# Expert rows accumulated into a DRAM tensor of token rows, and discarded 512-column products ahead of eight scan output banks

**Profiler page.** How to read it: one execution, slowest core, us unless ns; L and a number is a source line. 1 busy time by engine, 2 the same in 40 slices (tenths; PEclk the granted TensorE clock), 3 DMA queues, 4 the chain that set the end, 5 groups by cost and what they waited for, 6 DMA issues and landing times.

```text
span 802.6 us, 13999 instructions
## 1 busy us (share of the span) xinstructions
PE 678.2 (84%) x3863; PEld 543.1 (68%) x3864; DVE 432.3 (54%) x1243; ACT 242.4 (30%) x473; POOL 279.9 (35%) x203
## 2 busy tenths in 40 slices
PE   6999879999957887843399999999999999999910
PEld 2566658887535665633288888888888888888810
DVE  3666673365435686797354454554445454455526
ACT  3444431111124844314032423223332323222204
POOL 7000010000102255766920272716463173710036
PEclk9998875599996977875599999999999999999965
DMA  9000017000210000412340004040414104000054
GB/s 288 14 0 2 0 49 162 1 0 1 112 46 1 1 2 0 178 57 90 120 185 27 26 26 183 26 183 26 183 33 183 33 27 183 26 28 27 26 181 146
DMA packets 33524, 57.88 MB, mean 72 GB/s; under 512 B 13328, under 2 KB 28432, under 8 KB 32208
## 3 DMA queue, kind: packets, MB, share of 16 engines
q1 hardware_dynamic: 24368, 42.88, 15.6%
q0 software_dynamic: 3360, 9.25, 3.2%
q10 hardware_dynamic: 5760, 5.33, 2.4%
HBM read 44.90 MB, written 12.54 MB: 72 GB/s over the span
## 4 chain that ended last, share of the span: by engine, by line
PE 70%; DVE 13%; POOL 6%; ACT 4%; issue 3%; DMA 2%; POOLq 0%; DVEq 0%; SPq 0%; ACTq 0%
PE bank L1944 25%; PE bank L1964 12%; PE bank L1634 6%; PE bank L1754 4%; PE bank L1954 4%; PE bank L1739 3%; POOL experts_w L760 3%; PE bank L1742 2%; PE bank L1644 2%; PE bank L1863 1%; DVE small L1205 1%; PE bank L1774 1%; PE bank L1824 1%; POOL small L647 1%; PE bank L1930 1%
## 5 line engine op out<-in xcount | busy, mean ns | idle before, releaser
L1944 PE MATMUL bank<-experts_w,experts_x 128*128 x912 | 231.1, 402 | 3.0 <-POOL experts_w L760 1.5
L1944 PEld LDWEIGHTS bank<-experts_w,experts_x 128*128 128x128 f32 x912 | 167.3, 190 | 39.3 <-issue 4.2
L1563 DVE TENSOR_TENSOR region<-region,bank 128x512 f32<-128x512 f32 x76 | 52.3, 688 | 171.7 <-ACT region L1003 171.7
L1964 PE MATMUL bank<-experts_w 128*128 x912 | 127.6, 289 | 1.9 <-DVE experts_w L1567 1.2
L1003 ACT ACTIVATE region<-bank 128x512 f32<-128x512 f32 x76 | 45.4, 597 | 246.2 <-PE bank L1944 246.1
L1964 PEld LDWEIGHTS bank<-experts_w 128*128 128x128 f32 x912 | 113.7, 191 | 2.3 <-issue 2.3
L771 POOL DMA_INDIRECT yrows<-region,rid x38 | 36.9, 972 | 203.4 <-DVE region L1577 191.3
L760 POOL TENSOR_TENSOR experts_w<-wstage,experts_w 128x3072 f32 x12 | 81.8, 6819 | 5.9 <-issue 5.9
L647 POOL TENSOR_TENSOR small<-small 128x4 f32<-128x4 f32 (+4 forms) x18 | 28.4, 1577 | 149.5 <-DVE small L1197 113.5
L1634 PE MATMUL bank<-xcol,region 128*128 128x512 f32 x128 | 58.9, 620 | 7.3 <-DMA xcol<-in_xT 7.3
L1567 DVE TENSOR_TENSOR experts_w<-bank,experts_w 128x512 fp32r<-128x512 f32 x76 | 51.9, 683 | 1.4 <-issue 1.4
(11 more groups left out here) (305 smaller groups left out, 1028.0 us busy)
## 6 DMA issues: line engine op xcount, KB each, us to landing
wstage<-in_w_exp SPq DMA_DIRECT2D x8, 3072.0 KB, 10.8
region<-slots ACTq DMA_DIRECT2D x40, 130.0 KB, 2.1
region<-yrows SPq DMA_DIRECT2D x8, 512.0 KB, 7.9
xcol<-in_xT SPq DMA_DIRECT2D x4, 512.0 KB, 7.3
xtok<-in_x SPq DMA_DIRECT2D x1, 2048.0 KB, 12.8
region<-in_ctxT SPq DMA_DIRECT2D x1, 2048.0 KB, 7.9
region<-in_ctx SPq DMA_DIRECT2D x4, 512.0 KB, 9.2
out<-xtok SPq DMA_DIRECT2D x4, 512.0 KB, 2.9
```

Of the source, the lines that this page charges most:

```text
L1563: dve.tensor_tensor(hmid[:, u], gsil[:, u], bank[2 * u + 1][:, :], ALU.mult).then_inc(mid_done, 1)
L1944: mm = pe.matmul(bank[2 * u + m][:, :], (xTh, xTl)[a][:, s, k, :], moving(off, w, m * KD * F + k * F + u * HALF, HALF), start=(k == 0 and ...
L1964: mm = pe.matmul(bank[6][:, 0:D], (hTh, hTl)[a][:, u, c, :], moving(off, w, 2 * KD * F + (4 * u + c) * D, D), start=(u == 0 and c == 0 and ...
```

**Old kernel.**

| what | before |
|---|---|
| median of the timed runs | 802.03 us |
| the profiled execution's own time | 804.1 us |
| its span | 802.6 us |
| busy: TensorE, VectorE, ScalarE, GpSimd | 678.2, 432.3, 242.4, 279.9 us |
| granted TensorE clock, mean of the span | 0.88 |
| granted clock 112 to 116 us; 121 to 124 us; 145 to 149 us; 157 to 159 us; 160 to 164 us | 1.00; 0.50; 0.50; 0.50; 1.00 |
| scatter to `yrows`: issue to landing, min, median, max | 2.4, 2.4, 8.8 us |
| first and last issue of that scatter | 416.9, 768.5 us |

**Reference program.**

```python
# x: (4, 512, 256) -> T = 2048 token rows of D = 256
x = layernorm(x + scan_layer(x))             # state-space scan, 512 inner channels
x = layernorm(x + mlstm(x, ctx, ctx))        # 4 heads
x = layernorm(x + experts(x))                # 8 experts, each token goes to its best two

def experts(x):
    logits = x @ gate_w
    mult, sel = sparse_mixer_routing(logits)                       # top 2
    w = sum(mult[:, :, None] * (sel[:, :, None] == arange(E)), 1)  # T x E, two non-zero per row
    h = silu(x @ w1[e]) * (x @ w3[e])
    return einsum('etf,efh,te->th', h, w2, w)
```

**Patch.**

1. A DRAM tensor `total` replaces `yrows`. SyncE stores the finished token rows of the second layer into it (five stores, and one of a zero row block for padding rows), two of them between the loads of the first two experts' weights. The scatter of each expert block adds to `total` (`compute_op=ALU.add`); both choices of a token go to the same row, so the row number needs no offset T. At the end one load per batch brings the sums; the two additions are gone, and the last norm works in `ya` and not in `xtok`.
2. For batches 0 and 1, two bf16 products of 512 columns over all 128 rows are put ahead of the products of each of the eight output banks. Their result is overwritten by the first real product (`start=True`).

```diff
@@ SyncE
-            for e in range(2):
-                if e:
-                    sp.wait_ge(w_ready, 1)
-                sp.dma_start(wstage, w_exp[e]).then_inc(w_loaded, 16)
+            def residual(u):
+                first, n = UNITS[u]
+                sp.wait_ge(x2_done, u + 1)
+                sp.dma_start(total[first * P:(first + n) * P, :].rearrange("(i p) d -> p i d", p=P),
+                             xtok[:, first:first + n, 0:D]).then_inc(total_set, 16)
+            sp.dma_start(wstage, w_exp[0]).then_inc(w_loaded, 16)
+            sp.wait_ge(consts_done, 1)
+            sp.dma_start(total[T:T + P, :], padrow[:, 0:D]).then_inc(total_set, 16)
+            for u in range(2):
+                residual(u)
+            sp.wait_ge(w_ready, 1)
+            sp.dma_start(wstage, w_exp[1]).then_inc(w_loaded, 16)
+            for u in range(2, len(UNITS)):
+                residual(u)
...
             for b in range(B):
-                for k, dst in ((0, ya), (1, yb)):
-                    sp.dma_start(dst[:, b * NQ:(b + 1) * NQ, :],
-                                 yrows[k * T + b * S:k * T + (b + 1) * S, :].rearrange("(i p) d -> p i d", p=P)
-                                 ).then_inc(y_back[b], 16)
+                sp.dma_start(ya[:, b * NQ:(b + 1) * NQ, :], total[b * S:(b + 1) * S, :].rearrange("(i p) d -> p i d", p=P)
+                             ).then_inc(y_back[b], 16)
@@ GpSimd
-                pool.indirect_dma_start(out=yrows, out_offset=bass.IndirectOffsetOnAxis(ap=rid[:, s:s + 1], axis=0),
-                                        in_=yout[:, s], in_offset=None).then_inc(y_sent[s], 16)
+                pool.indirect_dma_start(out=total, out_offset=bass.IndirectOffsetOnAxis(ap=rid[:, s:s + 1], axis=0),
+                                        in_=yout[:, s], in_offset=None, compute_op=ALU.add).then_inc(y_sent[s], 16)
...
+            pool.wait_ge(total_set, 16 * (1 + len(UNITS)))
             pair(0)
...
-            def expert_rows(b):
-                tiles = slice(NQ * b, NQ * (b + 1))
-                pool.wait_ge(y_back[b], 32)
-                pool.tensor_tensor(ya[:, tiles, :], ya[:, tiles, :], yb[:, tiles, :], ALU.add).then_inc(rows_added, 1)
-            expert_rows(0)
             for b in range(B):
-                if b + 1 < B:
-                    expert_rows(b + 1)
                 rsqrt(NQ, NQ * b)
@@ ScalarE
-                    n, row = NQ * b + k, xtok[:, NQ * b + k, 0:D]
+                    n, row = NQ * b + k, ya[:, NQ * b + k, :]
@@ VectorE
-                dve.tensor_scalar(m[:, 3:4], rest, float(T), xg[:, s, D:D + 1], ALU.mult, ALU.add)
+                dve.tensor_scalar(m[:, 3:4], xg[:, s, D:D + 1], 1.0, None, ALU.mult)
...
-            dve.wait_ge(scattered, 16 * 2 * NT)
             for b in range(B + 1):
                 if b < B:
-                    tiles = slice(NQ * b, NQ * (b + 1))
-                    dve.wait_ge(rows_added, b + 1)
-                    link(dve.tensor_tensor(xtok[:, tiles, 0:D], xtok[:, tiles, 0:D], ya[:, tiles, :], ALU.add))
-                    norm_stats(NQ * b, NQ, 1e-5, NQ * b)
+                    dve.wait_ge(y_back[b], 16)
+                    norm_stats(NQ * b, NQ, 1e-5, NQ * b, ya)
@@ TensorE
                 for j in range(NJ):
                     o = claim(("y", b, j))
+                    for _ in range(LONG if b < 2 else 0):
+                        pe.matmul(o[:, :], before16[:, :], bc(never16[:, :], 1, [P, NQ, P]), start=True, stop=True)
```

More of the change, by code:

```diff
@@ L61 @@
 LO_PARTS = 12
+LONG = 2
 STATE_LIMIT, DECAY_LIMIT = 99.0, 80.0
@@ L67, in decoder_kernel @@
     slots = nc.dram_tensor("slots", [(E * REGION) + P, ROW], F32).ap()
-    yrows = nc.dram_tensor("yrows", [2 * T + P, D], F32).ap()
+    total = nc.dram_tensor("total", [T + P, D], F32).ap()
     yscan = nc.dram_tensor("scan_out", [P, B, NJ, S], F32).ap()
@@ L181, in decoder_kernel @@
         ya = region2[:, 0:NT * D].rearrange("p (i d) -> p i d", d=D)
-        yb = region2[:, NT * D:2 * NT * D].rearrange("p (i d) -> p i d", d=D)
         woutT = sb("woutT", NJ * D)[:, :].rearrange("p (j d) -> p j d", j=NJ)
@@ L409, in decoder_kernel @@
         prob_done, heads_done, resid_done, x2_done = (sem(n) for n in ("prob_done", "heads_done", "resid_done", "x2_done"))
-        var_done, rs_done, rows_added = sem("var_done"), sem("rs_done"), sem("rows_added")
+        var_done, rs_done = sem("var_done"), sem("rs_done")
         scale2_done = sem("norm2_scale_done")
@@ L424, in decoder_kernel @@
         y_sent = [sem(f"y{s}_sent") for s in range(2)]
+        total_set = sem("total_set")
         y_back = [sem(f"yback{b}_loaded") for b in range(B)]
@@ L516, in _ @@
                 sp.dma_start(out[b * S:(b + 1) * S, :].rearrange("(i p) d -> p i d", p=P),
-                             xtok[:, b * NQ:(b + 1) * NQ, 0:D]).then_inc(out_done, 16)
+                             ya[:, b * NQ:(b + 1) * NQ, :]).then_inc(out_done, 16)
             sp.wait_ge(out_done, 16 * B)
@@ L1201, in ask, with norm_stats @@
                 return asked[0]
-            def norm_stats(first, n, eps, at):
+            def norm_stats(first, n, eps, at, rows=xtok):
                 for k in range(n):
-                    ins = dve.bn_stats(stats[:, at + k, :], xtok[:, first + k, 0:D])
+                    ins = dve.bn_stats(stats[:, at + k, :], rows[:, first + k, 0:D])
                 link(ins)
```

**Predicted.** TensorE's clock was taken to bound the scan's output stage, with the tail as second place. From 802 us, -10 (clock), -8.5 (tail) and +1.5 gave 785 us; range 777 to 804 us.

**Outcome.** Faster: a run takes 2.9% less time than it did.

The changed kernel took 780.96 us (median of 4 runs, 778.98 to 782.42) against 804.44 us for the kernel before, measured beside it: a ratio of 0.971, with a 95% interval of 0.9679 to 0.9742. It is faster by 3%. The medians are over all executions; a ratio leaves out those more than 1.5% above the fastest of their kernel, such as one of 789.3 us in experiment 4, and can differ by a few thousandths from the quotient of the two medians.

The account below looks back on a forecast made before the run.

Parts of the forecast that it names:

- Where the limit lies: Scan's output stage: TensorE never idle, so its clock limits; a bank costs 3.57 us at 1.2 GHz, 1.95 us at 2.4.
- The clock rises within the first batch: Output stage: 16 discarded bf16 products lift TensorE's clock within the first batch, near 130 us.
- the term: Output stage: gain from the lifted clock, net of the discarded products, about -10 us.
- the price of the discarded products: Output stage, batches 0 and 1: about 4.5 us if the clock rises, 6.8 us if it stays low.
- the time that was left: Output stage after a rise near 130 us: the remaining 26 us halve to 13.
- "wider, all-row" products: Line 1754, kernel before: the clock rose only after some 3.4 us of these products.
- The tail: Kernel's end: eight loads become four, two additions per batch go; about -10 us, -8.5 us after the accumulating scatter's cost.
- an earlier start of the statistics: Tail: the first statistics wait for one load and start near 776 us, not at 780.7 us.
- a quicker pace of ScalarE: Tail: batches follow at ScalarE's 2.07 us rather than the 4.4 us seen between batches.
- The accumulating scatter in the loop: Expert loop: longer scatter mostly hides in a 4.7 us block period; behind weight loads it may cost 1 to 2 us.
- The forecast rival: Expert loop: scatter outlasts a block, paces 38 blocks, +19 us; with low clock 819 us; slower outcome given 0.08.
- The sum: Whole kernel: 802 less 10 for the clock, less 8.5 for the tail, plus 1.5, giving 785 us.

Follow-up runs that it names:

- experiment 4: Changed kernel with a plain scatter in place of the accumulating one, leaving out the sum of a token's rows: 778.05 us, ratio 0.9637.

**Why the prediction held, and where it was off.**

The main cause of the measured outcome is TensorE's clock in the scan's output stage. With the discarded products added to the kernel before and nothing else changed, the time fell from 804.7 to 789.0 us (ratio 0.979). The second cause is the shorter tail: with the new scatter and its tail alone it fell to 794.6 us (ratio 0.988). Together they gave 0.971.

- **Where the limit lies (right).** The prediction took the output stage to be bound by TensorE alone, at 3.57 us a bank at the low clock and 1.95 us at the high one. After the change a bank costs 2.29 us with its discarded products, and the stage, from its first mixing product to the end of the first output projection, took 33.0 us instead of 47.5 us, 14.5 us less. The stage had also begun 1.4 us earlier, so at its end the changed kernel was 15.9 us ahead (148.66 against 164.60 us), and 15.0 us of that reached the experts: their first scatter was issued at 401.9 instead of 416.9 us. With the new scatter and its stores alone, 1.0 us was lost on the same way, about half of it before the first store of token rows.
- **The clock rises within the first batch (right, and earlier than said).** Forecast for about 130 us, it came at 123 us, in the first bank. So the term was mis-sized: -10 us forecast, -14.5 us measured. That the rise came in the first bank was not foreseen with a reason, and it is in part luck: the same products found it at 134 us in another execution. The other part of the size was the price of the discarded products: 4.5 us forecast, about 3 us measured. The real products over 128 rows are cheaper right behind them (1.71 us instead of 2.00 us at the low clock, 0.89 us instead of 1.09 us at the high one), so a bank at the high clock pays 0.34 us for them and not 0.54 us. Against this, the forecast halved the time that was left, which was a little too much: a bank goes from 3.57 to 1.95 us.
- **Why it rises (the named property was too many).** The prediction called the added products dense, and pointed to "wider, all-row" products where the clock had risen before. Of these only "all-row" stood the test. With four narrow fp32 products over all 128 rows per bank in place of the two wide ones the clock rose too (788.7 us). With the same number of them over 32 rows it stayed at 0.50 until the first output projection, and the kernel was slower than before (807.95 us, ratio 1.0056).
- **The tail (right, a little small).** Forecast -8.5 us, of it 1 to 2 us paid to the accumulation; measured -10.8 us. The forecast added up two things, an earlier start of the statistics and a quicker pace of ScalarE, and both came: the statistics began 7.9 us after the last scatter's issue instead of 12.2 us, and ScalarE's work was no longer broken up by waits (8.0 us instead of 11.8 us). The pace of 4.4 us between batches on which it counted held only between the first two batches of the kernel before (787.51 to 791.96 us); the third followed after 3.3 us, and the last two ran on without a wait. (The forecast's own terms, 4.7 us and three times 2.3 us, make 11.7 us and not 10 us.) A third part was left out: from the first statistics to ScalarE's first tile it took 4.0 us instead of 6.8 us. Before, VectorE had the next batch's addition (1.22 us) and a statistics step of 1.37 us, which now takes 0.17 us, ahead of that tile's factor. With a plain scatter in its place the tail was 22.0 instead of 23.3 us, so the accumulation costs 1.3 us there.
- **The accumulating scatter in the loop (right).** It lands after 3.8 us instead of 2.4 us, GpSimd needs 1.55 us instead of 0.97 us to issue it, and it waited in five places, 47.8 us in all, for a predecessor that landed late. Most of that is no new waiting: GpSimd's idle time ahead of its scatters was 203.4 us before and is 190.3 us now. The loop grew by 0.7 us, against 1 to 2 us forecast. The forecast set the landing against a block period of 4.7 us; this was misread. The scatters are mostly issued 9.6 us apart (426.06, 435.62, 445.18 us in the kernel before), 351.6 us for 37 intervals, so there was twice the room. After a late one the next issues come closer together, and the schedule is caught up (after the change 468.46, 479.62, 488.60 us). The forecast rival, a scatter that paces the 38 blocks for +19 us, did not occur. The Trainium skill, page "DMA: Bandwidth & Descriptors", section "Rules for kernel authors", says that an accumulating DMA reads its destination and writes it later, with nothing holding the bytes in between. The longer landing agrees with it. This kernel lets GpSimd wait for one scatter before the next, which keeps the second row of a token from passing the first.
- **The sum.** 802 - 10 - 8.5 + 1.5 gave 785 us. The spans show -15.0 + 0.7 - 10.8 = -25.1 us; the medians, -23.5 us. Of the lead, 1.4 us were already there when the output stage began (115.67 against 117.07 us), and the forecast had no term for them. The discarded products come later, so they did no work there yet. The other executions with added products began this stage at 115.7 or at 116.8 to 116.9 us, and the one without any at 117.08 us; the cause of this stays open.

What stays open: when exactly the clock rises. With the products ahead of batch 0 alone it rose at about 134 us in the execution profiled, although TensorE's instructions up to there were those of the changed kernel, where it rose at 123 us. With one discarded product per bank, the four times fell into two pairs 9 us apart.

**What to carry to other kernels.**

Look at the granted clock of each stage beside TensorE's busy share: a stage that is busy from end to end can still run at half speed, and then a few discarded products over all rows can lift the clock. Here a bank of 3.57 us took 2.29 us with them, 0.34 us of which is their price at the high clock. Once the clock was up it stayed up without them through the next batch, so they may be needed at the start of a stage only. Try it with the added work over all 128 rows; the same work over 32 rows only added its own time here. An accumulating scatter replaced loads and additions at the end of this kernel at little cost (about 2 us for 10.8 us), with a landing of 3.8 us in the middle and blocks that mostly came 9.6 us apart.

**What the runs showed of the hardware.**

- In the kernel before, TensorE was busy for 20.00 of the 20.00 us from 120 to 140 us, and the granted clock was 0.50. The Trainium skill, page "TensorE: Matmul & The Clock Gate", section "HAM oscillation — how this bites in real kernels", puts its rule of thumb as avoiding idle gaps. This case shows that the absence of gaps is not enough: the clock stayed at 1.2 GHz from about 118 to 155.7 us, through a mixture of products over 128, 64 and 32 rows, and for about 46 us when more 32-row products were mixed in.
- Once high, the clock held through the same mixture: batches 2 and 3 of every run profiled, and batch 1 in the run whose products were discarded in batch 0 only, ran at 1.00 with none added.
- The same instructions of TensorE found the rise at 123 us in one execution, at about 124 us in another and at 134 us in a third.
- Products over 128 rows cost less behind others over 128 rows than behind those over 32 rows: four fp32 ones took 0.89 us at the high clock behind two bf16 products (0.54 us) or behind four fp32 ones (1.09 us), and 1.09 us behind 32-row products. So two discarded bf16 products added 0.34 us to a bank and not 0.54 us.
- Accumulating 128 rows of 1 KB into DRAM took GpSimd 1553 ns to issue instead of 972 ns, and 3.8 us to land instead of 2.4 us; with the plain scatter put back into the changed kernel both prices returned (975 ns and 2.4 us).
